# Local attention: softmax weights transposed on TensorE, values laid out by DMA, keys in one buffer per layer

## The edit

- VectorE's transpose, pc, pTh, v_halo and the moves out of pc are gone. The weights of heads c and c+8 lie side by side (prob[:, c]) and one TensorE transpose per c turns both, into the two banks of the scores. Two ScalarE copies bring them to pT.
- SyncE copies the values of each tile into v_win, per window of 64 keys, with heads 0 to 7 on the lower 64 partitions and 8 to 15 on the upper: 16 moves of 64 KB per tile. v has two buffers in place of four.
- A head's values are four matmuls, one per window, each with 64 keys, 64 columns and 32 queries, in place of one over 128 keys and 128 queries, and values_before.
- kT holds the keys of a whole layer with 32 zeroed columns ahead, so a window's scores are always one matmul of 64 keys, that of window 0 too. k_tok has one buffer in place of two, and its copy waits for the rotation of the tile before.

```diff
+                        for h in range(2):
+                            cols = slice(h * HALF, (h + 1) * HALF)
+                            before, own = slice(h * DH, h * DH + WIN), slice(h * DH + WIN, (h + 1) * DH)
+                            wait_tile(sp, qkv_read[4 + h], s)
+                            wait_tile(sp, av_done[h], s - 2)
+                            for w in range(NW):
+                                rows = slice(w * WIN, (w + 1) * WIN)
+                                sp.dma_start(v_win[own, s % 2, w], v[rows, s % 2, cols]).then_inc(v_placed[h], 16)
+                                if w:
+                                    last = v[(w - 1) * WIN:w * WIN, s % 2, cols]
+                                elif s % NT:
+                                    last = v[P - WIN:, (s - 1) % 2, cols]
+                                else:
+                                    last = v[rows, s % 2, cols]
+                                sp.dma_start(v_win[before, s % 2, w], last).then_inc(v_placed[h], 16)
...
+                def weights_turned(a, h):
+
+                    wait_tile(act, p_turned[h], a)
+                    wait_tile(act, av_done[0], a - 1)
+                    wait_tile(act, av_done[1], a - 1)
+                    nc.scalar.activation(pT[:, 4 * h:4 * h + 4, :], sim[:, h, :].rearrange("p (c q) -> p c q", q=P), ACT.Copy)\
+                        .then_inc(p_read[h], 1)
...
+                    if tile(a):
+                        weights_turned(a, 0)
+                        weights_turned(a, 1)
                     if tile(s):
                         turned(s, 2)
                         turned(s, 3)
...
-                        wait_tile(act, pc_ready, s - 1)
...
+                        wait_tile(act, p_turned[1], s - 1)
...
+                            if tile(s):
+                                act.wait_ge(v_placed[c - 4], v_moves(s))
...
-                        nc.vector.transpose(pc[:].rearrange("p k n q z -> p n z k q"),
-                                            prob[:].rearrange("p (n z) (k j) -> p n z k j", z=QUADS, j=WIN)).then_inc(pc_ready, 1)
...
+                def turn_weights(a):
+
+                    wait_tile(pe, p_ready, a)
+                    for h in range(2):
+                        for m in range(4):
+                            i = nc.tensor.transpose(sim[:, h, m * P:(m + 1) * P], prob[:, 4 * h + m].rearrange("p a k -> p (a k)"), ident)
+                        i.then_inc(p_turned[h], 1)
+
+                def values(a, half):
+
+                    if half == 0:
+                        for h in range(2):
+                            pe.wait_ge(v_placed[h], v_moves(a))
+                            if tile(a + 1):
+                                wait_tile(pe, tr_read[2 + h], a + 1)
+                    wait_tile(pe, p_read[half], a)
+                    for c in range(4 * half, 4 * half + 4):
+                        for w in range(NW):
+                            for h in range(2):
+                                rows = slice(h * DH, (h + 1) * DH)
+                                last = nc.tensor.matmul(turn_ps[h][c % 2 * DH:(c % 2 + 1) * DH, c // 2 * P + w * WIN:c // 2 * P + (w + 1) * WIN],
+                                                        v_win[rows, a % 2, w, c * DH:(c + 1) * DH], pT[rows, c, w * WIN:(w + 1) * WIN],
+                                                        start=True, stop=True, skip_group_check=True)
+                                if c == PAIRS - 1 and w == NW - 1:
+                                    last.then_inc(av_done[h], 1)
...
                     if part == 0:
-                        wait_tile(pe, exp_ready, s - 1)
                         for h in range(2):
+                            wait_tile(pe, p_read[h], s - 1)
                             nc.tensor.matmul(sim[:, h, :], id_b[:], mask_sb[:, int(not halo), :], start=True, stop=False,
...
                     if tile(g):
                         project(g, (0, 1))
+                    if tile(a):
+                        turn_weights(a)
                     if tile(s):
                         wait_tile(pe, rotk_ready, s)
                         turn_rotated(s, rot_k, (2, 3), 1)
...
-                    if tile(a) and a % NT:
-                        pe.wait_ge(halo_placed, halo_moves(a))
-                        values_before(a, 0)
-                        values_before(a, 1)
```

More of the change, by code:

```diff
@@ L78, in build @@
         epscol = sb("epscol", [P, NALL])
-        pT = sb("pT", [P, QUADS, P, QUADS])
-        pTh = sb("pTh", [P, QUADS, WIN, QUADS])
         fh = sb("fh", [P, 3, P])
@@ L247, in _ @@
                         rstd_of(pool, mv[:, tiles], ve[:, tiles], rstd[:, tiles], HT, R["aggr1"], R["var1"], R["rstd1"], h + 1)
-                    nc.gpsimd.memset(pT[:], 0.0)
-                    nc.gpsimd.memset(pTh[:], 0.0)
                     nc.gpsimd.memset(fh[:], 1.0).then_inc(consts_set, 1)
@@ L537, in build @@
         xs_lo = sb("xs_lo", [P, 2, P])
-        k_tok = sb("k_tok", [P, 2, INNER])
+        k_tok = sb("k_tok", [P, INNER])
         sq = sb("sq", [P, 2, INNER])
@@ L543, in build @@
         rot_k = sb("rot_k", [P, 2, INNER])
-        v = sb("v", [P, 4, INNER])
+        v = sb("v", [P, 2, INNER])
+        v_win = sb("v_win", [P, 2, NW, HALF])
         qT = sb("qT", [P, PAIRS, P])
-        kT = sb("kT", [P, 2, PAIRS, P])
+        kT = sb("kT", [P, PAIRS, WIN + MAIN])
         mx = sb("mx", [P, HEADS])
@@ L549, in build @@
         off = sb("off", [P, HEADS])
-        prob = sb("prob", [P, HEADS, KEYS])
+        prob = sb("prob", [P, PAIRS, 2, KEYS])
+        pT = sb("pT", [P, PAIRS, P])
         rs = sb("rs", [P, HEADS])
         ri = sb("ri", [P, HEADS])
-        pc = sb("pc", [P, 2, QUADS, WIN, QUADS])
-        v_halo = sb("v_halo", [P, 2, P])
         oT = sb("oT", [P, 2, PAIRS, P])
@@ L589, in build @@
         p_ready = sem("p_ready")
-        pc_ready = sem("pc_ready")
         rotk_parts = sem("rotk_parts")
-        pt_placed = sem("pt_placed")
-        halo_placed = sem("halo_placed")
+        p_turned = [sem(f"p_turned{n}") for n in range(2)]
+        p_read = [sem(f"p_read{n}") for n in range(2)]
+        v_placed = [sem(f"v_placed{n}") for n in range(2)]
         av_done = [sem(f"av_done{n}") for n in range(2)]
@@ L644, in layer, with v_moves @@
             return g // NT
[L646 to L656, removed]
+        def v_moves(g):
+            return 16 * 2 * NW * (g + 1)
         def rotate(eng, dst, src, g, n):
@@ L712, in inverse_norms @@
                     nc.gpsimd.tensor_tensor(rn[:, w, :], ss[:, w, :], neghalf[:], ALU.pow).then_inc(rn_ready[w], 1)
+                nc.gpsimd.memset(kT[:, :, 0:WIN], 0.0).then_inc(consts_set, 1)
                 for s in STEPS:
@@ L724, in _ @@
                         wait_tile(pool, tr_done[3], g - 1)
-                        rotate(nc.gpsimd, rot_k, k_tok[:, g % 2, :], g, 2).then_inc(rotk_parts, 1)
+                        rotate(nc.gpsimd, rot_k, k_tok[:], g, 2).then_inc(rotk_parts, 1)
                         wait_tile(pool, rotk_parts, g)
@@ L740, in turned @@
                     src = turn_ps[u % 2][:].rearrange("p (i t) -> p i t", t=P)
-                    dst = qT if u < 2 else kT[:, s % 2]
+                    k0 = WIN + s % NT * P
+                    dst = qT if u < 2 else kT[:, :, k0:k0 + P]
                     nc.scalar.activation(dst[:, (u % 2) * 4:(u % 2) * 4 + 4, :], src, ACT.Copy).then_inc(tr_read[u], 1)
+                def weights_turned(a, h):
[4 more added lines that the diff above has]
+                        .then_inc(p_read[h], 1)
                 def square_q(g, h):
@@ L751, in _ @@
                 for s in STEPS:
-                    g, f, e = s + 1, s - 2, s - 3
+                    g, a, f, e = s + 1, s - 1, s - 2, s - 3
                     if tile(s):
@@ L760, in _ @@
                             wait_tile(act, ss_ready[1], g - 1)
-                            nc.scalar.activation(k_tok[:, g % 2, cols], bank[c][:], ACT.Copy)
+                            wait_tile(act, rotk_parts, g - 1)
+                            nc.scalar.activation(k_tok[:, cols], bank[c][:], ACT.Copy)
                             nc.scalar.activation(sq[:, 1, cols], bank[c][:], ACT.Square).then_inc(qkv_read[c], 1)
+                    if tile(a):
+                        weights_turned(a, 0)
+                        weights_turned(a, 1)
                     if tile(s):
@@ L786, in _ @@
                         wait_tile(act, offset_ready, s)
-                        wait_tile(act, pc_ready, s - 1)
-                        for h in range(HEADS):
-                            i = nc.scalar.activation(prob[:, place(h), :], sim[:, h % 2, (h // 2) * KEYS:(h // 2 + 1) * KEYS], ACT.Exp,
+                        wait_tile(act, p_turned[1], s - 1)
+                        for h in (8 * a + c for c in range(PAIRS) for a in range(2)):
```

(24 more changed lines are left out.)

## The program it belongs to

```python
DEPTH, HEADS, DIM_HEAD, WINDOW = 6, 16, 64, 32
def local_attention(q, k, v):          # b, h, n, d
    bq, bk, bv = windows of 32 tokens
    bk2, bv2 = look(bk), look(bv)      # window before + own: 64 keys
    sim = jnp.einsum('bhwie,bhwje->bhwij', bq, bk2) * QK_SCALE
    sim = jnp.where(mask, -jnp.finfo(sim.dtype).max, sim)
    attn = jax.nn.softmax(sim, -1)
    return jnp.einsum('bhwij,bhwje->bhwie', attn, bv2)
for i in range(DEPTH):
    x = attn_layer(shift_tokens(x), Wqkv[i], q_scale[i], k_scale[i], Wo[i]) + x
    x = ffn_layer(shift_tokens(x), ln_g[i], ln_b[i], W1[i], b1[i], W2[i], b2[i]) + x
```

## Baseline

| | |
|---|---|
| median of two runs | 789.27 us (785.45 to 793.08) |
| the profiled execution | 783.15 us, span 781.3 us on the slowest core |
| busy share of the span | PE 80%, PE weight loads 64%, DVE 80%, ACT 62%, POOL 63% |
| chain that ended last | DVE 32%, PE 26%, SyncE's queue 15%, DMA 11% |
| moves of weights into pT | 210 issues of 64 KB |

### Its profile

How to read it: one execution, slowest core, us unless ns; L and a number is a source line. 1 busy time by engine, 2 the same in 40 slices (tenths; PEclk the granted TensorE clock), 3 DMA queues, 4 the chain that set the end, 5 groups by cost and what they waited for, 6 DMA issues and landing times.

```text
span 781.3 us, 21021 instructions; the slowest of 8 cores (767.4 to 781.3 us)
## 1 busy us (share of the span) xinstructions
PE 628.7 (80%) x8567; PEld 503.0 (64%) x8567; DVE 626.6 (80%) x1033; ACT 486.4 (62%) x1061; POOL 496.1 (63%) x307
## 2 busy tenths in 40 slices
PE   3127668899998888989788988898888998989665
PEld 1015446777776777777676876776776776767554
DVE  6985586899788998788898779997798887878544
ACT  2402466676786676777766677677767765777511
POOL 2672776787766676676666667777567687666301
PEclk9757899999999999999999999999999999999786
DMA  8100201131411220311311311313211311111110
GB/s 227 45 0 12 77 16 35 25 87 36 116 33 29 49 75 19 108 32 36 76 46 35 110 24 24 93 36 94 50 34 32 83 24 26 33 35 32 32 41 10
DMA packets 58608, 39.61 MB, mean 51 GB/s; under 512 B 8336, under 2 KB 56592, under 8 KB 57744
## 3 DMA queue, kind: packets, MB, share of 16 engines
q1 hardware_dynamic: 57264, 37.47, 19.3%
q10 hardware_dynamic: 1248, 0.79, 0.4%
HBM read 19.43 MB, written 0.33 MB: 25 GB/s over the span
## 4 chain that ended last, share of the span: by engine, by line
DVE 32%; PE 26%; SPq 15%; DMA 11%; issue 4%; POOL 1%; ACT 1%; POOLq 0%; DVEq 0%; ACTq 0%
PE bank L962 14%; DMA pT<-pc 10%; DVE pc L913 8%; SPq L697 7%; SPq L698 7%; DVE prob L904 5%; DVE rs L900 4%; DVE ss L806 4%; DVE ss L808 4%; PE bank L1062 4%; PE bank L973 3%; DVE flin L893 2%; DVE oT L813 1%; DVE xs_hi L883 1%; DVE ri L902 1%
## 5 line engine op out<-in xcount | busy, mean ns | idle before, releaser
L712 POOL TENSOR_TENSOR rn<-ss,neghalf 128x16 f32<-128x16 f32 x60 | 180.2, 3004 | 29.6 <-DVE ss L808 29.6
L789 ACT ACTIVATE prob<-sim,off,qsc 128x64 f32<-128x64 f32 x480 | 145.5, 442 | 29.9 <-DVE off L868 29.7
L962 PE MATMUL bank<-pT,v 128*64 128x128 f32 x960 | 116.2, 409 | 55.1 <-DMA pT<-pc 55.0
L962 PEld LDWEIGHTS bank<-pT,v 128*64 128x64 f32 x960 | 85.4, 173 | 78.0 <-DMA pT<-pc 61.0
L664 POOL TENSOR_TENSOR rot_k<-k_tok,tab 128x1024 f32<-128x1024 f32 x30 | 71.2, 2372 | 86.1 <-DVE k_tok L873 86.1
L950 PE MATMUL bank<-w_hi,xs_hi 128*128 128x512 f32 x180 | 82.8, 460 | 5.4 <-ACT v L795 2.2
L742 ACT ACTIVATE qT<-bank 128x512 f32<-128x512 f32 x60 | 36.1, 605 | 70.1 <-PE bank L934 70.1
L806 DVE TENSOR_REDUCE ss<-sq 128x16 f32<-128x1024 f32 x60 | 72.2, 1204 | 7.1 <-ACT sq L762 7.1
L668 POOL TENSOR_TENSOR rot_k<-k_tok,tab 128x512 f32<-128x512 f32 x60 | 75.5, 1279 | 0.0
L727 POOL TENSOR_TENSOR rot_k<-rot_k 128x1024 f32<-128x1024 f32 x30 | 71.1, 2370 | 2.4
L749 ACT ACTIVATE sq<-bank 128x512 f32<-128x512 f32 x60 | 36.0, 600 | 58.4 <-DVE rot_q L668 44.6
(11 more groups left out here) (154 smaller groups left out, 1490.4 us busy)
## 6 DMA issues: line engine op xcount, KB each, us to landing
pT<-pc SPq DMA_DIRECT2D x210, 64.0 KB
w_whole<-wqkv SPq DMA_DIRECT2D x6, 1536.0 KB, 8.0
wo_sb<-wo SPq DMA_DIRECT2D x6, 512.0 KB, 5.5
v_halo<-v SPq DMA_DIRECT2D x96, 32.0 KB, 1.9
w_sb<-w SPq DMA_DIRECT2D x6, 384.0 KB, 5.6
pTh<-pc SPq DMA_DIRECT2D x96, 16.0 KB, 1.8
w_sb<-w2b SPq DMA_DIRECT2D x6, 192.0 KB, 5.5
qk_sb<-qk_rows SPq DMA_DIRECT2D x6, 128.0 KB, 8.1
```

Source lines behind the costliest of these rows:

```text
L712: nc.gpsimd.tensor_tensor(rn[:, w, :], ss[:, w, :], neghalf[:], ALU.pow).then_inc(rn_ready[w], 1)
L789: i = nc.scalar.activation(prob[:, place(h), :], sim[:, h % 2, (h // 2) * KEYS:(h // 2 + 1) * KEYS], ACT.Exp, bias=off[:, h:h + 1], scale= ...
L962: last = nc.tensor.matmul(turn_ps[h][DH * e:DH * (e + 1), m * P:(m + 1) * P], v[:, a % 4, head * DH:(head + 1) * DH], pT[:, m, :, 2 * h + ...
```

## Expected

The prediction took TensorE's work, 17.3 us a step after the change, plus 1.4 us of remaining waits as the bound: 18.7 us. Thirty steps saving 2.4 us each take 72 us from 783, giving 711 us, range 682 to 748.

## On the chip

The kernel now needs 4.8% less time.

| | before | after |
|---|---|---|
| median of all executions | 785.32 us (783.16 to 799.70, 10) | 759.10 us (746.83 to 779.61, 11) |
| ratio, 95% interval | | 0.9517 (0.9441 to 0.9594) |
| profiled execution, span of its slowest core | 781.3 us | 766.5 us |
| span and mean granted clock of core 2 | 780.2 us, 0.918 | 741.6 us, 0.924 |

The kernel is 4.8% faster, about 747 us where the kernel before takes 785 us.

A forecast was written before the change was run, and what follows sets the result against it.

The forecast's parts named there:

- The transfer costs TensorE 2.4 us a step, 72 us in all: TensorE's wait for the transfer of weights, about 2.4 us per step; over thirty steps its removal saves 72 us.
- The 21.1 us: Step of the kernel before, read between two starts of VectorE's transpose, 21.1 us apart.
- VectorE loses 2.05 us a step: On VectorE, the change takes away 2.05 us of work per step.
- 128 small matmul records take 2.6 us: On TensorE, the new values matmuls: 128 small records, mostly two overlapping, estimated at 20 ns each, 2.6 us.
- The way to slower: Small records still taking 120 ns, two overlapping: 7.7 us, step at least 22.4, about 822 us; slower by over 2%: 0.03.
- TensorE's work falls to 17.3 us a step: TensorE's work per step: 18.6 - 3.84 (values) - 1.06 (halo) + 1.03 (transposes) + 2.6 (small matmuls) = 17.3 us.
- The 18.6 us it started from: TensorE's work per step in the kernel before: busy 176.4 of 200 us, taken as 18.6 us.
- TensorE's work plus 1.4 us of waits makes the step, 18.7 us: The new step: TensorE's 17.3 us of work plus 1.4 us for waits that stay, 18.7 us.
- The loop that was named instead: Weights, key copies, scores, maximum and exponentials, said to form one loop nearly as long, hence 1.4 us of remaining waits.

## Afterwards

### Why the kernel is faster, and by half of what was predicted

The direction was right: 711 us was predicted (682 to 748), the ratio gives about 747 us, at the edge of the range. That it lies inside is owed to the width of the range; 38 us were gained where 72 were added up, and the step time was reasoned from the wrong loop.

**The main cause.** Before, every step had TensorE wait for the softmax weights, which went through a VectorE transpose (2.06 us), seven SyncE issues (0.6 us each) and a transfer (3.5 us). With that wait alone taken from the old kernel (the first tile's weights serve every tile), it took 753.16 us where it took 786.47 us (ratio 0.9578): 33 us, most of the measured gain. With VectorE's transpose and the moves gone as well it took 717.52 us, 36 us less again. So the old route cost 69 us in all. The change gains about 38 us (785 less 747): its own new work and waits give back 30 us of the 69.

**The transfer costs TensorE 2.4 us a step, 72 us in all.** Too high for the wait: the trace has 53.4 us on one core, 1.8 us a step, and without it the kernel was 33 us faster, 1.1 us a step. That the whole old route, transpose included, cost 69 us comes close to 72 by luck, since the 2.4 us are 21.1 us of a step less the 18.7 forecast for the new one. The 21.1 us came from one good stretch; the mean of 25 steps was 22.1 to 22.2 us on seven of the eight cores.

**VectorE loses 2.05 us a step.** Right, and worth more than its place in the prediction shows: with the wait gone, the old kernel lost 36 us more by it and the moves. Where the next layer's weights are also split, VectorE was busy 20 to 21 us of a step. Put back into the changed kernel, the transpose costs only 15 us, since VectorE there waits for TensorE at another place.

**128 small matmul records take 2.6 us.** Nearly right: 2.76 us, and up to 4.3 us with the gaps among them. The way to slower, two abreast at 60 ns a record and 822 us in all, did not happen; they took 22 ns each.

**TensorE's work falls to 17.3 us a step.** The fall of 1.3 us was right, the level was not: at full clock its mean busy time on core 2 went from 19.8 to 18.4 us. The 18.6 us it started from were the busy share of 200 us, 0.88, times a step of 21.1 us that was too short; times 22.15 us it is 19.5 us.

**TensorE's work plus 1.4 us of waits makes the step, 18.7 us.** This is the step that failed. At full clock the changed kernel takes 19 to 21.2 us, and 21.1 us on the mean of core 2. What sets the long steps is a loop of 21.06 us (read in one step at full clock) between two engines, and not a sum on one: the projections, turns and output product on TensorE (10.76 us), then VectorE's row from the statistics of the feed-forward to the residual sum x_tok (10.29 us), for which TensorE's next row waits. The loop that was named instead (weights, key copies, scores, maximum, exponentials) does not set them: with the transposes of the weights issued later in it the steps got shorter. In three ways the change meets the real one:

- The eight TensorE transposes of the weights stand in it, 0.87 us. Issued a few matmuls later, behind what VectorE waits for, with no other difference, the kernel took 735.83 us at the lowest and 748.02 us in median where it took 746.83 and 759.10 us, and its loop-bound steps 20.4 to 20.6 us in place of 21.2 us.
- In the long steps the cheaper values matmuls run beside VectorE's part, so the 2 us they save are idle time at the end of the row: TensorE waited 28.5 us for x_tok on one core. Needless matmuls of 1.4 us a step put into that gap left the time as it was (ratio 0.9497 against 0.9517), and the long steps at full clock at 21.2 us. One step in each of four layers did grow, by 0.7 to 0.9 us, so there TensorE's work counts.
- Behind the wait the clock often falls, as it did behind the old one (13 times on core 2 of the kernel before, nearly always at a wait for the weights). The forecast had no term for it, and little of it was won back: of 550 stretches of 1 us on core 2, 54 were at low clock (granted under 0.95) before and 48 after. With the gap filled there were 4. Core 7 of the changed kernel by stretch: from and to, length, busy us and records of PE, PEld, DVE, ACT and POOL, granted clock, DMA share, GB/s.

```profile
372.00:374.00 2.00, 1.46 (x66) 1.35 (x60) 2.00 (x2) 1.21 (x1) 1.47 (x1) 1.00 0.03 8
374.00:376.50 2.50, 0.61 (x7) 0.42 (x5) 2.40 (x6) 1.35 (x5) 0.18 (x1) 0.84 0.00 0
376.50:378.50 2.00, 2.00 (x11) 1.67 (x11) 1.72 (x4) 2.00 (x8) 2.00 (x1) 0.50 0.00 0
378.50:380.50 2.00, 2.00 (x7) 1.61 (x6) 1.68 (x2) 1.90 (x7) 2.00 (x3) 0.50 0.04 8
380.50:382.50 2.00, 2.00 (x9) 1.81 (x9) 1.94 (x3) 1.32 (x3) 1.92 (x2) 0.50 0.14 35
382.50:385.00 2.50, 2.50 (x24) 2.50 (x24) 2.46 (x4) 0.41 (x1) 2.50 (x2) 0.99 0.43 108
```

TensorE was busy 0.61 of 2.5 us, and for the next 6 us ran at 0.50, which is 1.2 GHz; six projection matmuls took 2.46 to 2.56 us where they take 1.40 us at full clock. On core 2 of the changed kernel this came nine times.

In the loop also stands VectorE's line 856, an 85x128 product: 2.44 us in the steps in which GpSimd splits weights at that moment, and 0.28 us in the others, in both kernels. The Trainium skill, "SBUF — State Buffer", section "SBUF: two separate sides", says that VectorE and GpSimd share a pair of ports by an exclusive lock, held for a whole instruction, and that a VectorE operation with two SBUF inputs takes part in it against a GpSimd operation that reads SBUF. The trace agrees: the product ended 0.15 us after GpSimd's instruction, which had begun 0.13 us ahead of it. The effect is in both kernels and explains part of the length of the loop, not the difference.

**What stays open.** The 0.6 to 0.8 us a step of the transposes and the low-clock time may account for much of the 30 us between the changed kernel and the old one without wait and transpose; no run took both away together. How much of the rest falls to the two ScalarE copies, the moves of the values or the waits on the single k_tok and kT buffers was not tried one by one.

### What to carry to other kernels

Before a step time is summed on the busiest engine, follow the chain once round, from one instance of an instruction to its next, across at least five steps: work that is moved to an engine "with room" costs its full length if it lands between the two instructions that close the loop, and nothing if it lands beside it, as long as there is room (some 1.4 us a step here). What a part of an old route is worth depends on what else is there: the wait, 53 us in the list of one core, was worth 33 us; VectorE's transpose, 62 us of busy time, was worth up to 36 us in the old kernel once the wait was gone, and 15 us in the changed one. When an old wait is removed, look for where the same engine waits next, and put new work behind the operands that another engine is waiting for.

### What the runs showed of the hardware

- Waiting time alone did not decide whether TensorE's clock fell. On core 2 of the changed kernel TensorE waited twelve times 1.7 to 1.9 us for x_tok between 160 and 700 us, each time behind its values and output product. The granted clock went to half during or shortly behind eight of these waits and stayed at 1.00 at four, and no run here tells what made the difference. One of each, with the stretch before, the wait and the stretch behind it (columns as above; 0.67 is the mean of a stretch that was partly at half clock):

```profile
287.00:291.00 4.00, 3.35 (x132) 3.12 (x129) 4.00 (x5) 2.23 (x3) 3.11 (x2) 1.00 0.06 15
291.20:293.10 1.90, 0.05 (x1) 0.00 (x0) 1.80 (x6) 1.31 (x5) 0.13 (x1) 1.00 0.73 175
293.10:297.10 4.00, 3.96 (x29) 3.51 (x30) 3.78 (x7) 4.00 (x14) 4.00 (x3) 1.00 0.89 339
...
369.40:373.40 4.00, 3.29 (x134) 3.07 (x130) 4.00 (x5) 2.23 (x3) 3.10 (x2) 1.00 0.03 7
373.60:375.50 1.90, 0.04 (x1) 0.00 (x0) 1.79 (x6) 1.32 (x5) 0.14 (x1) 1.00 0.00 0
375.50:379.50 4.00, 3.97 (x18) 3.22 (x19) 3.89 (x8) 4.00 (x14) 4.00 (x3) 0.67 0.02 4
```

- In the old kernel without the wait for the weights, TensorE of core 2 stood idle 22 times for 0.9 to 1.4 us between 150 and 700 us, and its granted clock stayed at 1.00 throughout.
- Filling the 1.9 us gaps with full-size matmuls took the low-clock stretches of 1 us on core 2 from 48 to 4.
- 128 matmul records of 64x64 weights and 32 columns took 2.76 us; 256, each of them repeated at once, took 7.8 us with their gaps, 7.2 us without. A repeat of the same small matmul cost more than the first.
- VectorE's division of 128x1024, of 1.23 us, took 1.97 us or more in 27 of 30 steps of core 7 after, and in 6 of 30 before. In both kernels and on all eight cores, 480 divisions, it was the long one exactly where it met GpSimd's sum of the rotated keys (L716, before L727), and never where it met only GpSimd's power of the norms (L700, before L712). At 447.33 us it took 2.05 us and ended 1.08 us behind that sum. It lies where VectorE later waits for TensorE, so it does not lengthen the loop.
